# Macaron block on eight cores: first loads on two queues, parameters merged into the first weight, identity built on the chip, and the engines' lists in another order

### Which function is being tuned?

```python
x = attn_hidden_states                                   # (16, 256, 256), float32
x = x + 0.5 * ffn(layernorm(x))
x = x + attn(layernorm(x))
x = x + 0.5 * ffn(layernorm(x))

def ffn(x):        # two experts, each token takes the better one
    scores = softmax(einsum('bsh,eh->bse', x, Wg))
    top_expert = argmax(scores)
    out0 = gelu(x @ W0a.T + b0a) @ W0b.T + b0b           # 256 -> 512 -> 256
    out1 = relu(x @ W1a.T + b1a) @ W1b.T + b1b
    return out0 * mask0 + out1 * (1 - mask0)

def attn(x):       # state-space mixer: projection, causal convolution, scan, gate, norm
    gate, xBC, dt = split(x @ W_in)
    xBC = silu(causal_conv(xBC, 4 taps) + conv_b)
    x, B, C = split(xBC); dt = softplus(dt + dt_bias); dA = exp(-dt * exp(A_log))
    h_t = h_(t-1) * dA_t + dt_t * x_t * B_t;  y_t = h_t . C_t + D_skip * x_t
    y = y * silu(gate)
    return (y * rsqrt(mean(y * y) + eps) * norm_w) @ W_out
```

### What was edited?

- ScalarE's queue now issues the first two weight blocks ahead of ScalarE's own work; the parameters (57 columns) stand in front of the first block, in one transfer with it. SyncE's queue begins with the two tiles of x of sequence 0, then the two of sequence 1 in one transfer, then the third and fourth weight block.
- The identity is no longer loaded: GpSimd makes it from ones with `affine_select`. GpSimd's memsets come in another order, the ones used for it ahead.
- There are 30 warm-ups instead of 40: 26 ahead of the first turn and 4 behind it.
- The first high-part copy of the turned activations is made in two halves, each with its own count, and `product` now waits for the second half before its second pass. `pe_first` waits for the high part of the weight, and for the low part only ahead of the passes that read it; the passes are sorted so that these come behind the high by high ones.
- The list of every engine and the table of PSUM fills are in another order, from the first weights to the last FFN. Apart from that the work is the same.

```diff
--- before.py
+++ after.py
@@ -89,22 +89,21 @@
 NBANK = 8
 
 PSUM_FILLS = [
-    [("T", 0), ("L1", 0, 1), ("L2", 0, 0, 0), ("L2", 0, 1, 1), ("L2", 1, 0, 0), ("DT", 0), ("L2", 1, 0, 1),
-     ("SUM", 0), ("X", 1, 0), ("SUM", 1), ("L1", 2, 1), ("HP", 1), ("Y", 1, 1), ("L2", 2, 0, 0), ("L1", 3, 1),
-     ("L2", 3, 1, 0)],
...
@@ -148,16 +146,17 @@
 
 
 
-        stage_ab, stage_io = sb("stage_ab", n_wa + n_wb), sb("stage_io", n_wi + n_wo)
-        st_wa, st_wb = stage_ab[:, 0:n_wa], stage_ab[:, n_wa:n_wa + n_wb]
+        stage_ab, stage_io = sb("stage_ab", Q_END + n_wa + n_wb), sb("stage_io", n_wi + n_wo)
+        prm, staged = stage_ab[:, 0:Q_END], stage_ab[:, Q_END:Q_END + n_wa + n_wb]
+        st_wa, st_wb = staged[:, 0:n_wa], staged[:, n_wa:n_wa + n_wb]
         st_wi, st_wo = stage_io[:, 0:n_wi], stage_io[:, n_wi:n_wi + n_wo]
 
         def feature_major(place, at):
             return place[:, at:at + NQ * SEQ].rearrange("p (q n) -> p q n", q=NQ)
...
@@ -253,29 +252,34 @@
...
-
-
+        def product(pe, dst, lhs, rhs, ks, low_rhs=None, next_k=None, low_lhs=None, begin=True, end=True):
 
             passes = [(k, a, b) for k in ks for a, b in ((0, 0), (0, 1), (1, 0))]
             if low_rhs:
-                passes.sort(key=lambda kab: kab[2])
+                passes.sort(key=lambda kab: (kab[2], kab[1]))
             for n, (k, a, b) in enumerate(passes):
+                if next_k and n == 1:
+                    next_k()
+                if low_lhs and a and not passes[n - 1][1]:
+                    low_lhs()
                 if low_rhs and b and not passes[n - 1][2]:
                     low_rhs()
                 ins = pe.matmul(dst, lhs(a, k), rhs(b, k), start=begin and n == 0,
                                 stop=end and n == len(passes) - 1)
             return ins
 
-
         def pool_start(g):
+
             g.memset(warm, 1.0).then_inc(ones_set, 1)
+            g.memset(ones_rows[:, :].bitcast(F32), 1.0).then_inc(ones_rows_set, 1)
             g.memset(ones[:, :], 1.0).then_inc(ones_set, 1)
             g.memset(mhalf[:, :], -0.5).then_inc(ones_set, 1)
+            g.wait_ge(ones_rows_set, 1)
+            g.affine_select(ident, ones_rows[:, :].bitcast(F32), [[-1, P]], ALU.is_equal, 0.0, base=0,
+                            channel_multiplier=1).then_inc(ident_set, 1)
             g.memset(bo[:, :], 0.0).then_inc(bias_cleared, 1)
             g.memset(ones_row[0:1, :], 1.0).then_inc(ones_set, 1)
             g.memset(cpt[:, :], 0.0).then_inc(ones_set, 1)
-            g.memset(ones_rows[:, :].bitcast(F32), 1.0).then_inc(bias_cleared, 1)
 
         def pe_warm(pe, n):
@@ -350,7 +354,7 @@
 
         def act_ident4(a):
 
-            a.wait_ge(s_id, 16)
+            a.wait_ge(ident_set, 1)
             a.activation(ident4.rearrange("p (h n) -> p h n", h=4), ident.unsqueeze(1).broadcast_to([P, 4, P]),
                          ACT.Copy).then_inc(ident4_set, 1)
@@ -440,19 +447,26 @@
 
         def act_xt_hi(a, n):
             src, _ = filled(a, "T", n)
-            a.activation(xt[n % NSEQ][0].rearrange("p k n -> p (k n)"), src[:, :], ACT.Copy).then_inc(ln["xhi"], 1)
+            if n == 0:
+                for k in range(KD):
+                    a.activation(xt[0][0][:, k, :], src[:, k * SEQ:(k + 1) * SEQ], ACT.Copy).then_inc(ln["xhi"], 1)
+            else:
+                a.activation(xt[n % NSEQ][0].rearrange("p k n -> p (k n)"), src[:, :], ACT.Copy).then_inc(ln["xhi"], 1)
+
+        def xt_hi_there(eng, n, k=KD - 1):
+            eng.wait_ge(ln["xhi"], n + KD if n else k + 1)
 
         def dve_xt_lo(v, n):
-            v.wait_ge(ln["xhi"], n + 1)
+            xt_hi_there(v, n)
             src, done = filled(v, "T", n)
             v.tensor_tensor(xt[n % NSEQ][1].rearrange("p k n -> p (k n)"), src[:, :],
                             xt[n % NSEQ][0].rearrange("p k n -> p (k n)").bitcast(F32),
                             ALU.subtract).then_inc(done, 1)
 
-        def pe_by_xt(pe, n, dst, lhs):
+        def pe_by_xt(pe, n, dst, lhs, low_lhs=None):
 
             return product(pe, dst, lhs, lambda a, k: xt[n % NSEQ][a][:, k, :], range(KD),
-                           low_rhs=lambda: emptied(pe, "T", n))
+                           low_rhs=lambda: emptied(pe, "T", n), next_k=lambda: xt_hi_there(pe, n), low_lhs=low_lhs)
 
 
         def dve_gate(v, j):
@@ -479,11 +493,12 @@
             f, s = divmod(j, NSEQ)
             dst, done = fill(pe, "L1", j, p)
             norm = 2 * f * NSEQ + s
-            pe.wait_ge(ln["xhi"], norm + 1)
+            xt_hi_there(pe, norm, 0)
             if j < NSEQ:
-                pe.wait_ge(wa_split[1], p + 1)
+                pe.wait_ge(wa_split[0], p + 1)
             for m in range(2):
-                ins = pe_by_xt(pe, norm, dst[:, m * SEQ:(m + 1) * SEQ], lambda a, k: wa2[a][:, p, k, m * P:(m + 1) * P])
+                ins = pe_by_xt(pe, norm, dst[:, m * SEQ:(m + 1) * SEQ], lambda a, k: wa2[a][:, p, k, m * P:(m + 1) * P],
+                               low_lhs=lambda: pe.wait_ge(wa_split[1], p + 1))
             ins.then_inc(done, 1)
 
         def act_hidden(a, j, p):
@@ -491,7 +506,7 @@
...
             if j == 0:
-                a.wait_ge(s_prm, 16)
+                a.wait_ge(s_wa[0], 16)
             if n >= 2:
                 hidden_split(a, n - 2)
             func = ACT.Gelu if p < NPAIR // NEXP else ACT.Relu
@@ -965,21 +980,25 @@
...
-        xv = x.rearrange("(n p) d -> n p d", p=P)
+        xv = x.rearrange("(s t p) d -> s p t d", t=TPS, p=P)
         ov = out.rearrange("(n p) d -> n p d", p=P)
 
         def sp_x(sp, n):
-            sp.dma_start(X[:, n, :], xv[n]).then_inc(s_x[n], 16)
-
-        def sp_identity(sp):
-            sp.dma_start(cst[:, 0:P], ident_in).then_inc(s_id, 16)
-
-        def sp_params(sp):
-            sp.dma_start(prm[:, :], params).then_inc(s_prm, 16)
+            if n < TPS:
+                sp.dma_start(X[:, n, :], xv[0][:, n, :]).then_inc(s_x[n], 16)
+            else:
+                sp.dma_start(X[:, TPS:2 * TPS, :], xv[1]).then_inc(s_x[n], 16)
+
+        def load_wa(q, p):
+            first = Q_END + p * n_wa // NPAIR if p else 0
+            q.dma_start(stage_ab[:, first:Q_END + (p + 1) * n_wa // NPAIR], wa[p]).then_inc(s_wa[p], 16)
+
+        def act_loads(a):
+            load_wa(a, 0)
+            load_wa(a, 1)
 
         def sp_wa(sp, p):
-            cols = slice(p * n_wa // NPAIR, (p + 1) * n_wa // NPAIR)
-            sp.dma_start(st_wa[:, cols], wa[p]).then_inc(s_wa[p], 16)
+            load_wa(sp, p)
 
         def sp_gate(sp):
             sp.dma_start(wg_row[0:1, :], wg).then_inc(s_wg, 16)
@@ -1014,12 +1033,7 @@
         def _(sp):
             sp_x(sp, 0)
             sp_x(sp, 1)
-            sp_identity(sp)
-            sp_wa(sp, 0)
-            sp_params(sp)
-            sp_wa(sp, 1)
             sp_x(sp, 2)
-            sp_x(sp, 3)
             sp_wa(sp, 2)
             sp_wa(sp, 3)
             sp_gate(sp)
@@ -1039,105 +1053,105 @@
 
         @block.tensor
         def _(pe):
-            for n in range(0, 28):
+            for n in range(0, 26):
                 pe_warm(pe, n)
             pe_turn(pe, 0)
-            for n in range(28, 40):
+            for n in range(26, 30):
                 pe_warm(pe, n)
             pe_first(pe, 0, 0)
             pe_first(pe, 0, 1)
             pe_first(pe, 0, 2)
+            pe_turn(pe, 1)
             pe_gate_rows(pe)
-            pe_turn(pe, 1)
             pe_first(pe, 0, 3)
-            pe_first(pe, 1, 2)
             pe_first(pe, 1, 1)
             pe_first(pe, 1, 0)
             pe_second(pe, 0, 1, 0)
             pe_second(pe, 0, 0, 0)
+            pe_second(pe, 0, 0, 2)
+            pe_second(pe, 0, 0, 1)
             pe_second(pe, 0, 1, 1)
-            pe_second(pe, 0, 0, 1)
-            pe_second(pe, 0, 0, 2)
             pe_second(pe, 0, 0, 3)
             pe_second(pe, 0, 1, 2)
             pe_second(pe, 0, 1, 3)
+            pe_first(pe, 1, 2)
             pe_first(pe, 1, 3)
-            pe_second(pe, 1, 0, 0)
-            pe_second(pe, 1, 0, 1)
             pe_turn(pe, 2)
             pe_second(pe, 1, 1, 0)
+            pe_second(pe, 1, 1, 1)
             pe_bcdt(pe, 0)
             pe_pair(pe, 0, 'X', 0)
             pe_dt(pe, 0)
-            pe_second(pe, 1, 1, 1)
+            pe_second(pe, 1, 0, 0)
             pe_second(pe, 1, 0, 2)
+            pe_second(pe, 1, 0, 1)
             pe_second(pe, 1, 1, 2)
             pe_second(pe, 1, 0, 3)
             pe_second(pe, 1, 1, 3)
             pe_pair(pe, 0, 'X', 1)
             pe_pair(pe, 0, 'G', 0)
+            pe_bc(pe, 0)
             pe_sums(pe, 0)
-            pe_decay(pe, 0, 1, 0)
             pe_decay(pe, 0, 0, 1)
             pe_decay(pe, 0, 0, 0)
-            pe_bc(pe, 0)
             pe_turn(pe, 3)
             pe_pair(pe, 0, 'G', 1)
             pe_bcdt(pe, 1)
+            pe_decay(pe, 0, 1, 1)
+            pe_decay(pe, 0, 1, 0)
+            pe_cpt(pe, 0)
...
@@ -1145,84 +1159,85 @@
 
```

(266 more changed lines are left out.)

64 lines of the change are left out of this document (25 added, 39 removed), and 28 rows, old and new, of the table PSUM_FILLS.

### What did one profiled run look like?

The page is one execution under the profiler, slowest core; times in us unless marked ns, Lnnn a source line. Parts: engine busy times, 40 slices in busy tenths (PEclk is TensorE's granted clock), DMA queues, the critical chain, the costliest instruction groups (busy, mean ns, idle before and its releaser), DMA issues.

```text
span 103.0 us, 2201 instructions; the slowest of 8 cores (101.9 to 103.0 us)
## 1 busy us (share of the span) xinstructions
PE 96.8 (94%) x772; PEld 87.4 (85%) x772; DVE 76.8 (75%) x204; ACT 64.9 (63%) x127; POOL 38.8 (38%) x52
## 2 busy tenths in 40 slices
PE   5996699999999999999999999999999999999990
PEld 4695679999998999789977977899868999999980
DVE  0439479946964799999979799999997386932561
ACT  5015599998994543999659669889675601176600
POOL 6200030069647601997392262296414622000000
PEclk9999999999999999999999999999999999999999
DMA  2999999600000000000000000000000000010013
GB/s 60 100 252 285 331 279 248 243 3 0 0 6 6 0 0 0 0 6 0 0 0 0 0 3 6 0 0 0 10 0 0 0 0 0 6 51 0 0 51 102
DMA packets 3040, 5.28 MB, mean 51 GB/s; under 512 B 467, under 2 KB 1747, under 8 KB 3030
## 3 DMA queue, kind: packets, MB, share of 16 engines
q1 hardware_dynamic: 3030, 5.15, 18.1%
HBM read 4.62 MB, written 0.52 MB: 50 GB/s over the span
## 4 chain that ended last, share of the span: by engine, by line
PE 68%; DVE 13%; DMA 7%; issue 5%; SPq 3%; ACT 1%; DVEq 0%
PE bank L266 47%; DMA stage_ab<-in_wa 7%; DVE acc L616 6%; PE bank L893 4%; PE bank L943 4%; PE bank L437 3%; PE bank L531 2%; PE bank L889 2%; PE bank L820 2%; SPq L972 2%; DVE X L560 1%; PE bank L783 1%; SPq L982 1%; DVE st L378 1%; PE bank L854 1%
## 5 line engine op out<-in xcount | busy, mean ns | idle before, releaser
L266 PE MATMUL bank<-xt_hi,wa_hi 128*128 128x256 f32 x64 | 16.9, 287 | 1.8 <-DVE wa_lo L299 1.8
L266 PE MATMUL bank<-wb_hi,hid_hi 128*128 128x256 f32 x64 | 18.2, 284 | 0.0
L266 PE MATMUL bank<-wb_hi,hid_lo 128*128 128x256 f32 x64 | 17.9, 279 | 0.0
L266 PE MATMUL bank<-wb_lo,hid_hi 128*128 128x256 f32 x64 | 17.9, 279 | 0.0
L266 PE MATMUL bank<-xt_hi,wa_lo 128*128 128x256 f32 x64 | 16.5, 280 | 0.0
L499 ACT ACTIVATE hidf<-bank,prm 128x256 f32<-128x256 f32 x32 | 13.2, 469 | 4.0 <-PE bank L266 3.7
L616 DVE SCALAR_TENSOR_TENSOR acc<-bank,prm,acc 128x255 f32<-128x255 f32 (+5 forms) x30 | 13.6, 473 | 1.0 <-ACT acc L600 0.8
L512 DVE TENSOR_TENSOR hid_lo<-hidf,hid_hi 128x512 fp32r<-128x512 f32 x14 | 10.3, 760 | 5.3 <-ACT hid_hi L506 5.3
L266 PEld LDWEIGHTS bank<-xt_hi,wa_hi 128*128 128x128 f32 x64 | 12.1, 189 | 2.4 <-ACT xt_hi L443 1.2
L266 PE MATMUL bank<-xt_lo,wa_hi 128*128 128x256 f32 x64 | 12.9, 282 | 0.0
L266 PEld LDWEIGHTS bank<-wb_hi,hid_hi 128*128 128x128 f32 x64 | 12.0, 188 | 0.1
(11 more groups left out here) (129 smaller groups left out, 221.2 us busy)
## 6 DMA issues: line engine op xcount, KB each, us to landing
stage_ab<-in_wa SPq DMA_DIRECT2D x4, 256.0 KB, 6.0
stage_ab<-in_wb SPq DMA_DIRECT2D x2, 512.0 KB, 7.3
stage_io<-in_win SPq DMA_DIRECT2D x1, 640.0 KB, 10.1
X<-in_x SPq DMA_DIRECT2D x4, 128.0 KB, 4.0
stage_io<-in_win SPq DMA_DIRECT2D x2, 256.0 KB, 10.8
stage_io<-in_wout SPq DMA_DIRECT2D x1, 512.0 KB, 11.4
out<-X SPq DMA_DIRECT2D x4, 128.0 KB, 1.8
cst<-in_cst SPq DMA_DIRECT2D x1, 192.5 KB, 9.8
```

Of the source, the lines that this page charges most:

```text
L266: ins = pe.matmul(dst, lhs(a, k), rhs(b, k), start=begin and n == 0, stop=end and n == len(passes) - 1)
```

### How long did it take before?

| | |
|---|---|
| median of 3 runs | 104.57 us (104.22 to 104.63) |
| the profiled execution's own time | 104.79 us |
| its span on the slowest core (4) | 103.0 us; the others 101.9 to 102.2 us |
| granted TensorE clock | 1.0 on seven cores, 0.997 on one |
| TensorE busy | 96.8 us (94%) |
| VectorE busy | 76.8 us (75%) |
| ScalarE busy | 64.9 us (63%) |
| GpSimd busy | 38.8 us (38%) |

### Did it help?

Slower: a run takes 1.9% more time than it did.

The changed kernel takes 106.42 us (median of 10 runs, 105.87 to 107.26), the kernel before 104.54 us on the same chips (10 runs). The ratio is 1.0194, with a 95% interval of 1.0162 to 1.0227: slower by about 1.9 us, where 102.6 us was forecast. A ratio leaves out executions that took over 1.5% longer than the fastest of the same kernel, so it can differ a little from the quotient of the medians. The span of the slowest core, number 4 again, went from 103.0 to 104.9 us, and all eight cores are longer (103.3 to 104.9 us against 101.9 to 103.0) in the profiled executions.

What follows compares the result with a forecast made beforehand. TensorE was taken to bound the kernel from its first useful product on, and loads to bound the start; 1.0 + 0.7 + 0.3 = 2.0 us won gave 102.6 us, range 101.1 to 104.1 us.

Steps and rivals of the forecast that it cites:

- Step 1: At the start: the first weight, whose load was waited for until 7.42 us, comes earlier on its own queue; x decides.
- Step 2: At the start: x lands 0.7 us later, first product at about 7.9 us instead of 8.92, 1.0 us won.
- Step 3: At the third weight: its earlier issue wins 0.7 us of TensorE's 0.92 us gap.
- Step 4: In the mixer: the new order may shorten or lengthen TensorE's small stalls; 0.3 us counted as won.
- The scenario named for the other side: Start and mixer: x 2 us late, TensorE waits another 1 us for VectorE; about 105.5 us; slower by over 0.5%: 0.06.

### Why was the prediction wrong?

**The main cause.** The two first weights, issued on ScalarE's queue at the same moment as x on SyncE's, shared the DMA engines with x. The second tile of x was there at 7.20 us instead of 3.53 on the slowest core (6.4 to 7.6 us over the eight cores, 3.5 to 4.7 us before). The chain to the first product begins with x, so the first product moved from 8.92 to 11.18 us there (from 8.7 to 10.5 us in the mean of the eight cores), and TensorE, out of warm-ups at 6 us, idled for 3.6 us, after which its granted clock fell to 0.50 until about 15 us. With only these two loads put back on SyncE's queue the changed kernel took 102.81 us, 1.3% less than the kernel before (104.16 us on that chip); with only these two loads moved in the kernel before it took 106.65 us, 2.5% more. Both directions name the same part of the change.

**Step 1: the first weight on its own queue is there earlier.** True: its copy started at 4.92 us instead of 7.42. But that won nothing, since the product needs x as well, and x was now the later one.

**Step 2: x comes 0.7 us later, and the first product starts at 7.9 us, 1.0 us won.** This step failed. The delay of x was 3.7 us on the slowest core, five times the allowance, and the term of +1.0 us measured −2.3 us. The prediction took a small toll for granted, although two weights (284.5 KB with the parameters, and 256 KB) stood beside two tiles of x of 128 KB each, twice the bytes of x, and the page before already had the DMA engines 9 tenths busy in the second slice. The dose fits: in the changed kernel with one weight on the second queue the second tile of x came at 4.6 to 5.8 us, with two at 6.4 to 7.6, with none at 3.6 to 4.5, on the eight cores each. So a second queue as such is not what held x back. It looks as if each weight holds up one tile, which is argued from these times alone: the first tile came at 2.9 to 3.5 us with no weight beside it, at 3.6 to 5.2 with one and at 4.0 to 4.8 with two, and the second tile 0.6 to 1.7 us after the first with none, 0.6 to 1.3 us with one, but 2.1 to 3.1 us with two. The bytes do not account for all of it: from 5 to 6 us, with x still under way, the DMA engines of the slowest core were 0.52 busy and moved 105 GB/s, against 305 from 6 to 8 us, and what held x there is open.

The Trainium skill, "DMA: Bandwidth & Descriptors", section on queues, rings and completion order, says that the queues of SyncE and ScalarE are rings on the same 16 engines, and that each engine takes turns between the queues that have work, a packet at a time. The trace agrees: while both queues held work, the first weight (copied from 4.92 us) and the first tile of x (used from 4.75 us) arrived at nearly the same moment, and the second tile came more than 2 us behind the first only where a second weight stood in the other queue. No run here shows the turns themselves.

**Step 3: the third weight's gap, 0.7 us won.** The gap of 0.92 us ahead of the products of the third weight did vanish, for another reason than the one given: the start was so late that the weight was there. With the first two weights back on SyncE's queue, where the start is early again, the third weight is copied from 10.37 us and a gap of 0.37 us remains, so the earlier issue brought some 0.5 us (0.92 − 0.37, an estimate from the slowest cores of two runs on two chips).

**Step 4: the new order of the engines' lists, 0.3 us won.** Right in sign, by half in size: with loads and warm-ups equal, the new lists took 102.81 us and the old ones 103.41 us, a gain of 0.6 us.

**A term that was not in the sum: the clock.** The prediction did not ask what TensorE would do if x were late. That the change cut the warm-ups (from 28 to 26 ahead of the first turn, from 12 to 4 behind it) is not needed for the loss: in the kernel before with only the two loads moved, with all its 40 warm-ups, the clock fell too, on two to six of the eight cores. With 50 warm-ups ahead of the turn and the loads as changed the clock stayed whole and the ratio to the kernel before was 1.0080 instead of 1.0194: the fall of the clock cost about 1.1% (1.0194 − 1.0080), or 1.2 us; the two ratios are from different chips, each against the kernel before on its own. The slowest core of each profiled execution says where. From the first product to the end of the last VectorE step it took 91.55 us in the changed kernel (102.73 − 11.18) and 90.49 us with those warm-ups (101.12 − 10.63), so 1.1 us lies behind the first product. Another 0.4 to 0.5 us lies ahead of it: from the start of the turn to the first product it took 1.60 us at the lower clock (11.18 − 9.58), and 1.15 us with those warm-ups (10.63 − 9.48). In ten further executions of the changed kernel 5 of the 80 cores kept their clock, with spans of 101.1 to 102.9 us against 102.6 to 105.5 us of the others, and in each execution the slowest core was one that had lost it; whether x came sooner on those five is not known. The Trainium skill, "TensorE: Matmul & The Clock Gate", part 1, says that the throttled state is the default and that activity releases it; by that rule the trace agrees, as the clock of 0.50 followed the idle stretch and ended under steady work.

**The sum as it was,** on core 4: first product +2.3 us (with the slow turn in it), clock behind it +1.1, third weight's gap −0.9, and a rest of −0.6, worked out as what is left of the measured +1.85 us at the last VectorE step. That the rest is the new lists is not shown by this sum; measured by themselves they brought 0.6 us. The scenario named for the other side had the right first half, x 2 us late, and a wrong second half: it put another microsecond on the reordered mixer, where the clock took it, and gave the whole a chance of only 0.06.

Open: what the identity from GpSimd, the half copies, the later wait for the low parts, the merged transfers and the smaller number of warm-ups bring by themselves was not measured. Together with the earlier issue of the third weight they are what is left of the gain when the first weights stand on SyncE's queue and the old lists are used: 103.41 us against 104.16 us of the kernel before.

### What carries over to other kernels?

Here the second DMA queue added no bandwidth: the busiest fortieth of the span moved 337 GB/s in the changed kernel and 331 GB/s in the kernel before. What it changed was who had to wait. Whatever begins the longest chain should be alone under way, and bytes that are only needed later belong behind it in the same queue; before moving a load, add up what would be in flight beside it. Mend the order of the loads before bridging the wait: with the two loads put back the changed kernel was 1.3% faster than the kernel before, with 50 warm-ups instead of 26 it was still 0.8% slower. Where TensorE must bridge a wait with warm-ups, size them by the arrivals on all cores: with 58 the clock was whole, but on one core they ran until 10.13 us, 0.9 us past the moment when the normalised tiles were ready (9.23 us). And look at the granted clock of every core after any change that touches the start.

### What did the runs show of the hardware?

- The length of an idle stretch of TensorE did not decide by itself whether the clock fell. With one weight on the second queue, core 1 fell to a mean of 0.70 over 9 to 13 us after 2.06 us of idle and core 4 stayed at 1.00 after 2.18 us; in the kernel before with both weights moved, core 5 stayed at 1.00 after 3.73 us. In the profiled execution of the changed kernel, with idles of 2.2 to 3.9 us, all eight cores lost it (means over the span 0.967 to 0.984).
- The time of landing differs between cores by more than a microsecond under the same program: the second tile of x was used at 6.39 us on core 0 and 7.57 us on core 6 of the changed kernel. The slowest core sets the time, so a late start costs what it costs there.
- With TensorE busy for 94 to 96% of the span on all eight cores, the profiled execution of the kernel before showed a granted clock of 1.0 on seven of them and 0.997 on one.
